# Four-layer graph convolution on one core: 36 groups per block in place of 32, a node stage spread over three engines, one reduction for the maximum

## What was changed

The grid has 36 groups (23 single blocks, 13 pairs) and fewer overflow slots (`OVER`: 634 in all in place of 676), so that the passes fill five banks instead of four, each with at most eight groups; the node stage's two work areas share one bank. In the node stage the reciprocal root comes from ScalarE's Ln and Exp and one Newton step, the norm's output, the scaling of the maximum's exponential and the three casts are on ScalarE, and both biases enter as matmuls with the identity. A step marked "gap" ends the call that hands out steps. The maximum is one reduction over all slots. The layer's first loads are ordered one-hot table of block 0, edge rows of block 0, parameters, one-hot table of block 1, and the wait for the parameters stands behind the first adds. Left out below are the size of one constant and the second caller of `norm` (a path that does not run on this input).

```diff
@@ -20,9 +20,9 @@
 
 
 
-OVER = (39, 23, 21, 20, 19, 19, 18, 18, 17, 17, 17, 16, 16, 16, 16, 15, 15, 15, 15, 14, 14, 14, 14,
-        13, 13, 13, 13, 12, 12, 12, 12, 12, 11, 11, 11, 11, 10, 10, 10, 10, 9, 9, 9, 9, 8, 8, 7, 7, 6)
-EDGES = (64,) + (54,) * 2 + (52,) * 2 + (50,) * 4 + (48,) * 8 + (46,) * 8 + (44,) * 10 + (42,) * 14
+OVER = (36, 22, 20, 20, 19, 18, 17, 17, 17, 16, 16, 15, 15, 15, 15, 14, 14, 14, 14, 13, 13, 13, 13,
+        12, 12, 12, 12, 11, 11, 11, 11, 11, 11, 10, 10, 10, 10, 10, 9, 9, 9, 8, 8, 8, 8, 7, 7, 6, 5)
+EDGES = (64,) + (54,) * 2 + (52,) * 2 + (50,) * 6 + (48,) * 6 + (46,) * 8 + (44,) * 10 + (42,) * 14
 
 SCATTERED = 14
 
...
@@ -50,12 +50,12 @@
         self.NN = 128 * self.ND
         assert self.ND == len(OVER) == len(EDGES) == 2 * self.pairs - 1
 
-        self.singles = 15
+        self.singles = 23
         self.groups = [(b, 1) for b in range(self.singles)]
         self.groups += [(b, 2) for b in range(self.singles, self.ND, 2)]
         self.G = len(self.groups)
         self.ones = [sum(n for _, n in self.groups[:s]) for s in range(self.G + 1)]
-        assert self.ones[-1] == self.ND and self.G == 32
+        assert self.ones[-1] == self.ND and self.G == 36
 
         self.sorted = [d // 2 if d % 2 else self.ND - 1 - d // 2 for d in range(self.ND)]
         self.place = [self.sorted.index(b) for b in range(self.ND)]
...
@@ -228,7 +228,7 @@
                 except StopIteration as e:
                     return e.value
 
-        def norm(V, src, width, out):
+        def norm(V, A, src, width, out):
 
             for s in (0, 1):
                 q = V(VE.bn_stats(st[:, s, :], src[:, s, 0:width]))
...
@@ -238,15 +238,29 @@
                 q = V(VE.bn_aggr(mv[:, s, :], st[:, s, :]))
             yield
             vwait(q)
-            q = V(VE.tensor_scalar(nwf[:, 0, :], mv[:, :, 1], LN_EPS, None, ALU.add))
+            root, half, by, shift = (nwf[:, i, :] for i in range(4))
+            q = V(VE.tensor_scalar(half, mv[:, :, 1], LN_EPS, -0.5, ALU.add, ALU.mult))
+
+            AE.wait_ge(ve_s, q)
+            q = A(AE.activation(by, half, ACT.Ln, scale=-2.0))
+            AE.wait_ge(ae_s, q)
+            q = A(AE.activation(root, by, ACT.Exp, scale=-0.5))
+            for _ in range(3):
+                yield "gap"
+            VE.wait_ge(ae_s, q)
+            for c in (0, 1):
+                q = V(VE.scalar_tensor_tensor(by[:, c:c + 1], root[:, c:c + 1], half[:, c:c + 1],
+                                              root[:, c:c + 1], ALU.mult, ALU.mult))
             yield
-            q = yield from rsqrt_steps(V, nwf[:, 0, :], nwf[:, 1, :], nwf[:, 2, :],
-                                       nwf[:, 3, :], nwi[:, 0, :], q)
             vwait(q)
+            q = V(VE.scalar_tensor_tensor(root, by, 1.5, root, ALU.add, ALU.mult))
+            yield
+            vwait(q)
+            q = V(VE.scalar_tensor_tensor(shift, mv[:, :, 0], -1.0, root, ALU.mult, ALU.mult))
+            AE.wait_ge(ve_s, q)
             for s in (0, 1):
-                q = V(VE.tensor_scalar(out[:, s, 0:width], src[:, s, 0:width], mv[:, s, 0:1],
-                                       nwf[:, 1, s:s + 1], ALU.subtract, ALU.mult))
-            yield
+                q = A(AE.activation(out[:, s, 0:width], src[:, s, 0:width], ACT.Identity,
+                                    bias=shift[:, s:s + 1], scale=root[:, s:s + 1]))
             return q
 
         def encode_edges(P, A, ctx, begin):
...
@@ -1173,12 +1187,12 @@
             lc = ExitStack()
             with lc:
                 n_ep, ep_slots = 3, 24
-                n_gp = 4
+                n_gp = 5
                 ep = sb("ep_" + tag, [128, n_ep, ep_slots, 128], FP32, lc)
                 oh = sb("oh_" + tag, [128, 2, 128 * S.ones[-1]], BF16, lc)
                 xg = zr if final else None
-                gps = bank[0:4]
-                both, NA, NB = bank[4:6], bank[6], bank[7]
+                gps = bank[0:5]
+                both, NA, NB = bank[5:7], bank[7][:, 0:256], bank[7][:, 256:512]
                 pk_l = Landed(pk_s)
                 ohl_l = [Landed(s) for s in st_s[2:4]]
                 zp_l = Landed(st_s[5])
...
@@ -1271,26 +1285,24 @@
 
                 def most(d):
 
-                    n, src = S.S[d], xb[d % 2]
-                    q = max(k["over"][d], k["add"][d])
+                    vwait(max(k["over"][d], k["add"][d]))
                     if d >= 2:
                         VE.wait_ge(ae_s, k["cm"][d - 2])
-                    while n > 2:
-                        m = -(-n // 2)
-                        vwait(q)
-                        q = V(VE.tensor_tensor(mx[:, 0:64 * m], src[:, 0:64 * m],
-                                               src[:, 64 * (n - m):64 * n], ALU.max))
-                        n, src = m, mx
-                        yield
+                    q = V(VE.tensor_reduce(mx[:, 0:64], x_of(d, 0, S.S[d]).rearrange(
+                        "p (s f) -> p f s", f=64), AX.X, ALU.max))
+                    yield
                     vwait(q)
-                    q = k["topx"][d] = V(VE.scalar_tensor_tensor(
-                        top_x[:, d % 2, :], mx[:, 0:64], 0.0, mx[:, 64:128], ALU.max, ALU.max))
+                    q = k["topx"][d] = V(VE.tensor_scalar(top_x[:, d % 2, :], mx[:, 0:64], 0.0,
+                                                          None, ALU.max))
                     u, i = S.where[d]
                     AE.wait_ge(ve_s, q)
                     if u >= 2:
                         AE.wait_ge(ve_s, k["node", "den"][u - 2])
-                    k["cm"][d] = A(AE.activation(cm[:, u % 2, i, :], top_x[:, d % 2, :], ACT.Exp,
-                                                 scale=nt[:, 0:1]))
+                    q = A(AE.activation(cm[:, u % 2, i, :], top_x[:, d % 2, :], ACT.Exp,
+                                        scale=nt[:, 0:1]))
+                    AE.wait_ge(ae_s, q)
+                    k["cm"][d] = A(AE.activation(cm[:, u % 2, i, :], cm[:, u % 2, i, :],
+                                                 ACT.Identity, scale=npd[:, d:d + 1]))
 
                 def sub(d, i):
                     a, b = slices(d)[i]
...
@@ -1350,12 +1362,7 @@
                     vwait(V.n)
                     if u - 1 in k["node", "z"]:
                         VE.wait_ge(ae_s, k["node", "z"][u - 1])
-                    for i, d in enumerate(blocks):
-                        VE.wait_ge(ae_s, k["cm"][d])
-                        q = V(VE.tensor_scalar(cm[:, u % 2, i, :], cm[:, u % 2, i, :],
-                                               npd[:, d:d + 1], None, ALU.mult))
-                    yield
-                    vwait(q)
+                    VE.wait_ge(ae_s, k["cm"][blocks[-1]])
                     q = V(VE.tensor_tensor(D, D, cm[:, u % 2, :, :], ALU.subtract))
                     yield
                     vwait(q)
...
@@ -1369,7 +1376,6 @@
                     vwait(max(q, q_num))
                     q = V(VE.tensor_tensor(na[:, 3, :, :], na[:, 2, :, :], na[:, 1, :, :],
                                            ALU.mult))
-                    V(VE.tensor_tensor(h[:, u, :], h[:, u, :], b2, ALU.add))
                     yield
                     vwait(q)
                     zz = z[:, u, :].rearrange("p (s f) -> p s f", s=2)
...
@@ -1382,16 +1388,14 @@
                     q = A(AE.copy(ot[:, :], NB[:, 0:128]))
                     yield
                     PE.wait_ge(ae_s, q)
-                    q = P(PE.matmul(NA[:, 0:256], ot[:, :], w1, start=True, stop=True))
+                    PE.matmul(NA[:, 0:256], ident, b1, start=True, stop=False)
+                    q = P(PE.matmul(NA[:, 0:256], ot[:, :], w1, start=False, stop=True))
                     yield "linear1"
                     VE.wait_ge(pe_s, q)
-                    q = V(VE.tensor_tensor(hb[:, :, :].rearrange("p s c -> p (s c)"), NA[:, 0:256],
-                                           b1, ALU.add))
-                    yield
-                    vwait(q)
-                    q = yield from norm(V, hb, 128, hb)
+                    q = yield from norm(V, A, NA[:, 0:256].rearrange("p (s c) -> p s c", s=2),
+                                        128, hb)
                     yield "normed"
-                    PE.wait_ge(ve_s, q)
+                    PE.wait_ge(ae_s, q)
                     for s in (0, 1):
                         q = P(PE.transpose(NB[:, 128 * s:128 * s + 128], hb[:, s, :], ident))
                     yield "turned"
...
@@ -1399,16 +1403,20 @@
                     q = A(AE.activation(yt[:, :, :], NB[:, 0:256].rearrange(
                         "p (s c) -> p s c", s=2), ACT.Relu, bias=bb1, scale=g1))
                     PE.wait_ge(ae_s, q)
+                    PE.matmul(NA[:, 0:128], ident, b2, start=True, stop=False,
+                              skip_group_check=True)
                     for s in (0, 1):
                         q = P(PE.matmul(NA[:, 64 * s:64 * s + 64], yt[:, s, :], w2,
```

(62 more changed lines are left out.)

## The program it belongs to

```python
def _genconv(h, edge_attr, src, dst, w1, b1, g1, bb1, w2, b2, t):
    msg = jax.nn.relu(h[src] + edge_attr) + EPS_MSG
    m = msg * t
    seg_max = jax.lax.stop_gradient(jax.ops.segment_max(m, dst, num_segments=N))
    ex = jnp.exp(m - seg_max[dst])
    denom = jax.ops.segment_sum(ex, dst, num_segments=N)
    alpha = ex / (denom[dst] + 1e-16)
    agg = jax.ops.segment_sum(msg * alpha, dst, num_segments=N)
    out = h + agg
    z = jax.nn.relu(_layernorm(out @ w1 + b1, g1, bb1))
    return z @ w2 + b2
...
h = x @ enc_node_w + enc_node_b
e = edge_attr @ enc_edge_w + enc_edge_b
h = _genconv(h, e, src, dst, mlp1_w[0], ...)
for i in range(1, L):
    z = jax.nn.relu(_layernorm(h, ln_g[i], ln_b[i]))
    h = h + _genconv(z, e, src, dst, mlp1_w[i], ...)
return jax.nn.relu(_layernorm(h, ln_g[0], ln_b[0]))
```

## The kernel as it stood

| | before |
|---|---|
| median of 3 runs | 8198.29 us (8180.36 to 8199.42) |
| profiled execution | 8200.39 us, span 8196.2 us |
| TensorE matmul busy | 5236.3 us (64%) |
| TensorE weight load busy | 3582.1 us (44%) |
| VectorE busy | 4814.4 us (59%) |
| ScalarE busy | 1764.9 us (22%) |
| GpSimd busy | 4279.3 us (52%) |
| granted TensorE clock, mean | 0.747 |
| one scaling of the exponential of the maximum (L1355) | 263 ns |
| one cast of a row table part (L1448) | 220 ns |
| one bias add of the first linear (L1388) and of the second (L1372) | 417 and 293 ns |
| one step of the reciprocal root (L211) | 212 ns |

### Its profile

One profiled execution on the slowest core, in us unless ns is written; L12 is line 12 of the kernel. 1 busy time (PEld: TensorE's weight loads), 2 busy tenths in 40 slices (PEclk: granted clock), 3 DMA queues, 4 the chain that ended last, 5 costly groups with the idle time before them and its releaser, 6 DMA issues. The chain is left out here.

```text
span 8196.2 us, 112465 instructions
## 1 busy us (share of the span) xinstructions
PE 5236.3 (64%) x44676; PEld 3582.1 (44%) x44676; DVE 4814.4 (59%) x10914; ACT 1764.9 (22%) x2619; POOL 4279.3 (52%) x3850
## 2 busy tenths in 40 slices
PE   6535566556655676677467667746766764666776
PEld 6435555445654344344234444423444432434443
DVE  9323333222324687677467777746777774666777
ACT  3214444434442111111011111101111110111111
POOL 2244433343433566566456566555656656565675
PEclk9857676666565787788678788867778776777788
DMA  9913333233325343444334444343444424334442
GB/s 378 379 42 117 130 125 120 102 112 116 117 87 160 110 151 130 133 138 129 103 128 144 133 135 135 114 130 114 141 136 135 143 95 135 126 123 133 131 146 93
DMA packets 313908, 1116.65 MB, mean 136 GB/s; under 512 B 138995, under 2 KB 142245, under 8 KB 252309
## 3 DMA queue, kind: packets, MB, share of 16 engines
q1 hardware_dynamic: 163444, 839.13, 27.7%
q0 software_dynamic: 134800, 214.63, 10.7%
q10 hardware_dynamic: 15120, 55.50, 1.7%
HBM read 859.44 MB, written 249.52 MB: 135 GB/s over the span
## 5 line engine op out<-in xcount | busy, mean ns | idle before, releaser
L1228 POOL DMA_INDIRECT gb<-ztab,ovi x2704 | 3020.6, 1117 | 1072.3 <-issue 836.6
L1326 PE MATMUL bank<-ep_mid,keep 128*128 128x512 f32 (+3 forms) x3474 | 1729.5, 661 | 13.6 <-DVE ep_mid L1316 13.5
L1243 PE MATMUL bank<-zpw,oh_mid 128*128 128x64 bf16 x21609 | 882.7, 203 | 509.1 <-issue 402.2
L1326 PEld LDWEIGHTS bank<-ep_mid,keep 128*128 128x128 f32 x3474 | 758.9, 222 | 952.8 <-issue 893.7
L1243 PEld LDWEIGHTS bank<-zpw,oh_mid 128*128 128x128 bf16 x21609 | 792.4, 104 | 633.3 <-issue 616.6
L905 PE MATMUL bank<-byk,zpw 88*88 88x102 f32 (+13 forms) x4608 | 741.3, 335 | 459.4 <-issue 273.2
L905 PEld LDWEIGHTS bank<-byk,zpw 88*88 88x88 f32 (+13 forms) x4608 | 677.2, 233 | 504.4 <-issue 302.0
L886 DVE TENSOR_TENSOR zpw<-keep,kct 88x440 f32<-88x440 f32 (+13 forms) x468 | 290.9, 632 | 966.1 <-remote 507.0
L1457 POOL DMA_INDIRECT ztab<-zb,wri x147 | 216.5, 1473 | 1046.9 <-DVE zb L1448 613.2
L1407 DVE TENSOR_TENSOR h<-h,bank 128x128 f32<-128x128 f32 x100 | 28.8, 288 | 1217.7 <-PE bank L1403 1157.8
L1065 POOL DMA_INDIRECT ecell<-zpw,ptg x588 | 580.8, 988 | 308.6 <-issue 177.0
(11 more groups left out here) (222 smaller groups left out, 7190.3 us busy)
## 6 DMA issues: line engine op xcount, KB each, us to landing
oh_mid<-ohd SPq DMA_DIRECT2D x147, 1568.0 KB
oh_last<-ohd SPq DMA_DIRECT2D x49, 1568.0 KB
ea_in<-in_ea SPq DMA_DIRECT2D x101, 512.0 KB
enc<-es_out ACTq DMA_DIRECT2D x101, 512.0 KB
gb<-ztab,ovi POOLq DMA_INDIRECT x2704
ohd<-oh_lay SPq DMA_DIRECT2D x49, 576.0 KB
xb<-ecell SPq DMA_DIRECT2D x20, 1408.0 KB
ohd<-oh_lay SPq DMA_DIRECT2D x49, 512.0 KB
```

Source lines behind the costliest of these rows:

```text
L1228: at["g"][d] = ga_l[d % 2](GP.indirect_dma_start(gb[d % 2][:, 64 * v:64 * v + 64], None, T["ztab"], bass.IndirectOffsetOnAxis(ap=ovi[:, i: ...
L1243: q = PE.matmul(gps[j % n_gp][:, 64 * (s % 8):64 * (s % 8) + 64], oh[:, d % 2, at_oh:at_oh + 128], zp[:, b, 64 * part:64 * part + 64], sta ...
L1326: q = PE.matmul(both[d % 2][:, 0:w], ident, rows[:, 128 * (c - a):128 * (c - a) + w], start=(c == 0), stop=(c + 4 >= S.S[d]), skip_group_c ...
```

## Expected

The prediction took TensorE and VectorE, alternating in a 50.6 us loop over two blocks, as the bound: +2.6 and -3.3 us leave -0.7 in about 98 units, -70 us, hence 8125 us, between 7960 and 8310.

## Measured

Change in run time: +5.8%.

The changed kernel takes 8675.56 us (median of 8 runs, 8638.99 to 8684.40); the kernel before took 8192.49 us beside it (8178.65 to 8201.80). The ratio is 1.0584, 95% interval 1.0565 to 1.0603. The profiled execution after took 8664.6 us with a span of 8660.2 us and a mean granted clock of 0.742; before it was 8200.39, 8196.2 and 0.747. The preparation, up to the first one-hot pass, ends at 2646.85 us instead of 2566.89. So 80 us of the 464 us of span lie there, and the rest lies in the four layers.

A forecast was written before the change was run, and what follows sets the result against it.

The forecast's parts named there:

- The maximum in one operation: VectorE's part of the loop: the maximum, 3.9 us, becomes one operation of about 3.4 us, saving 0.7 with its gaps.
- VectorE's saving of 3.3 us a unit: VectorE's part of the two-block loop: shorter norm, departed work and maximum, less 0.9 given back, sum to -3.3 us.
- norm, bias and casts leave VectorE: VectorE's part: the second norm saves about 2.1 us; bias, scaling and casts that leave save about 1.4 us.
- TensorE's own +2.6 us a unit: TensorE's part of the two-block loop: longer sums (0.85 us) and two biases add 2.6 us for each unit.
- The bias matmul pair: TensorE's part: the bias ahead of the first linear repeats its 1.22 us.
- the second bias: TensorE's part: an added bias estimated at about 0.5 us.
- -0.7 us in about 98 units: Loop in the four layers: +2.6 us on TensorE and -3.3 on VectorE leave -0.7 us a unit, -70 us.
- The rival named in the prediction: Loop: ScalarE hand-overs or earlier gathers colliding with passes use up VectorE's saving; 2.6 us remain, 8450 us; slower had 0.25.
- The hand-overs: Node stage: hand-overs to ScalarE, one of two ways to use up VectorE's saving, giving 8450 us; slower had 0.25.
- The preparation: Before the layers: longer slots cost about as much as the 20 us that fewer gathers and load order may give.

## Looking back

### Why the prediction was wrong

The forecast was 8125 us, a gain of 0.8%; the kernel took 8675.56, 5.8% more than before. The prediction saw the loop over two blocks (a unit) as two parts in turn: TensorE's, from the first linear to VectorE's addition to h, and VectorE's, from there to the next first linear. It added 2.6 us to the first and took 3.3 from the second. As means over 60 units the first rose by 5.1 us (32.1 to 37.2) and the second stayed at 21.2.

**The main cause.** TensorE runs the one-hot passes of a unit's second block while GpSimd issues the gathers of blocks to come, and beside them they take several times their length. After the change this is worse: from their first matmul to the load that waits for them they take 20.2 us instead of 15.4, and that is +4.8 of the unit's +4.9. With all but one gather per block taken out they take 4.5 us in both kernels; the changed kernel then takes 7047.9 us and the kernel before 6906.2. So about 142 us of the loss of 483 are the change's own work (roughly, as these two ran on different chips), and the rest appears only beside gathers.

The part of the change that costs most is the maximum in one operation. With the reduction alone in the kernel before the ratio is 1.0381 (325 us on that chip); with the tree of pairwise maxima put back alone it falls from 1.0584 to 1.0316 (219 us by the ratios, 265 by the times, which are from two sets of runs). That it does so by holding up the passes isn't shown. With the tree back the passes of a unit's two blocks together take 26.3 us, no less than 25.3; before the change it was 20.8. They only lie elsewhere: those of the first block, which begin under VectorE's part, take 13.6 us instead of 5.1. VectorE's own time in the maximum is 277 us longer with the reduction than with the tree in the changed kernel, about as much as the tree gives back, though VectorE's part shows only 1.0 us of it in a unit.

**The maximum in one operation was mis-sized.** The prediction replaced 3.9 us of tree by "one of about 3.4 us" and booked -0.7 us. The reduction takes 5.535 us on average, and the clamp behind it 0.205. The tree took (427.8 + 332.5 + 44.2) / 196 = 4.10 us. It is +1.64 us a block, some 0.2 of it from the longer slots (the tree takes 4.33 us on the new grid). The prediction had no row for a reduction of this shape; its 3.4 us is what the tree's first step, 1.69 us for 1408 elements, gives for 2816. The reduction took 6.18 us for 3456 elements in one block, 1.79 ns an element. The Trainium skill, in "VectorE: DVE Perf Modes", section "Rules for kernel authors", calls tensor_reduce the slowest of VectorE's operations; the trace agrees as far as these two ways of taking a maximum go.

**VectorE's saving of 3.3 us a unit was used up.** VectorE's part stayed at 21.2 us. With the tree in place of the reduction it is 20.2, so about 1.0 us was there and the reduction took it; only one of a unit's two maxima lies in this part. That norm, bias and casts leave VectorE was judged rightly: with the old node stage back, the part is 24.0 us instead of 21.2 (2.8 us, forecast 3.5), and the kernel takes 1.0792 times the time before instead of 1.0584. Put alone into the kernel before, on another chip, the new node stage gave no time back (1.0030).

**TensorE's own +2.6 us a unit was of the right kind and too large.** The bias matmul pair took its 1.22 us as forecast, the second bias 0.49. Without gathers TensorE's part is 21.3 us against 20.1: +1.2 us, about 118 us in 98 units. Beside the gathers it is 37.2 against 32.1.

**The step that failed** is the sum itself, "-0.7 us in about 98 units". It took each engine's rows as lengths that stay as they are when another engine's work changes, and, as GpSimd has slack, it put the gathers' effect on the passes at nothing. But 11 of the 15.4 us of the second block's passes were delay beside the gathers before the change already (15.4 less the 4.5 that they take without), and this term grew by 4.8 us. The unit became 4.9 us longer where the sum said 0.7 shorter.

**The rival named in the prediction** was gathers that start earlier and collide with the passes, or hand-overs to ScalarE, at 8450 us. The collision was the right place, its price too low, and nothing shows that earlier gathers are the reason. The hand-overs alone aren't it: with the old node stage put back the changed kernel is slower (8825.1 us), and the new one alone in the kernel before is the same (1.0030).

**The preparation** was put at some 20 us for the longer slots, cancelled by the order of loads. The first pass starts 80 us later in the two traces. This moves from run to run: over all traces it starts at 2567 to 2601 us with the old grid and at 2611 to 2665 with the new one, so the term was too small, but by how much is rough.

**What stays open.** Why the passes wait beside gathers, why they wait longer after the change, and how the reduction costs its time isn't shown. It isn't plain sharing in time: in one unit the reduction had ended at 4550.74 us and the passes began at 4551.79. One difference is seen: beside the tree's pairwise operations a gather takes 1.77 us on average, beside the reduction 0.95, in an unbroken row of one every 1.25 us. Whether that row holds up TensorE was not tried apart. Also open is why the same change costs 5.8% in one set of runs and 2.1% on another chip, where the kernel before takes 8652 us instead of 8192; and why grid and node stage cost 3.2% together where the kernel before takes 8171 us (some 44 us of it in the preparation) when each alone is within 0.7% on that other chip.

### What to carry to other kernels

Before an operation of one engine is priced, look at what its neighbours do in that time: passes of 4.5 us that last 15 beside gathers are a term that can grow by itself, and taking the gathers out once shows how large it is (7047.9 us instead of 8676). A chain of pairwise maxima isn't slow because it has more operations: one reduction over a strided view took 5.74 us with its clamp, the tree over the same slots 4.33. Measure a new form of instruction by itself before it goes in with other changes.

### What the runs showed of the hardware

TensorE's matmuls start late beside indirect gathers. In one unit of the kernel after it started 21 of them in the 15.5 us from 4553.96 to 4569.50, and 99 in 5.45 us when the gathers had ended; with one gather per block, 147 take 4.45 us. The DMA engines were busy for 10% of the stretch, and the granted clock was 0.64, nearer to the lower of its two levels (1.2 of 2.4 GHz), which alone could no more than double a time. Windows of the kernel after: window, sum, then busy us of PE, PEld, DVE, ACT, POOL (count), clock, DMA share, GB/s.

```profile
4551.70:4575.10 23.40, 9.90 (x151) 7.87 (x148) 4.89 (x4) 2.86 (x3) 11.74 (x12) 0.64 0.10 18
```

The Trainium skill, "SBUF — State Buffer", section "Who interferes with whom", says that TensorE shares its ports with no other engine. No run here tests that: the profile doesn't show what these matmuls wait for.

Gathers slow down beside operations with two inputs in SBUF, and not beside the reduction. Timeline of GpSimd and VectorE in the kernel before, then in the kernel after:

```profile
4415.01 1.68 POOL L1228 DMA_INDIRECT gb<-ztab,ovi  x1 [0.30 <-issue]
4416.99 1.21 POOL L1228 DMA_INDIRECT gb<-ztab,ovi  x1 [0.30 <-issue]
```

```profile
4414.32 1.55 DVE L1281 TENSOR_TENSOR mx<-xb 128x1344 f32<-128x1344 f32 x1
4415.90 2.21 DVE L1281 TENSOR_TENSOR mx<-mx 128x704 f32<-128x704 f32 x4
```

```profile
4547.11 0.95 POOL L1242 DMA_INDIRECT gb<-ztab,ovi  x1 [0.30 <-issue]
4548.36 0.94 POOL L1242 DMA_INDIRECT gb<-ztab,ovi  x1 [0.30 <-issue]
4549.61 0.94 POOL L1242 DMA_INDIRECT gb<-ztab,ovi  x1 [0.30 <-issue]
```

The last three lie under one reduction, from 4545.77 to 4550.74; of the first two, the one from 4415.01 lies wholly beside the tree. Worked out over the whole traces, a gather takes 1.77 us on average wholly beside the tree (114 gathers), 0.95 wholly beside the reduction (451) and 0.94 beside an idle VectorE. The same section of the Trainium skill says that a VectorE instruction with two SBUF inputs contends with GpSimd's reads, and that tensor_reduce never does. The trace agrees: starts 2.10 us apart on average beside the tree, 1.26 us beside the reduction.

The logarithm and the exponential of each new norm load ScalarE's table anew each time. Groups by line of the kernel after:

```profile
L245 ACT ACT_TABLE_LOAD x200 | 256.6, 1283 | 3.6
L247 ACT ACT_TABLE_LOAD x200 | 256.6, 1283 | 3.6
L252 DVE SCALAR_TENSOR_TENSOR nwf<-nwf 128x1 f32<-128x1 f32 x400 | 69.9, 216 | 17.6 <-ACT nwf L247 17.0
```

That is 513 us on ScalarE, but VectorE's next step (L252) waited only 17.0 us for it in all. And the kernel before itself took 8170.61 and 8192.49 us in two sets of runs, 8652.36 and 8673.86 in two others, on other chips.
